# Query and key columns with d outer and head inner, and a second queue for the stores of the second half

### What is the reference?

```python
# layer 0: cross attention to the context, then the MLP
q = (layernorm(x) @ Wq)            # 16 heads x 16
k, v = layernorm(context) @ Wkv
x = x + softmax(q k^T * scale) v @ Wproj + bproj
x = x + gelu(layernorm(x) @ W1 + b1) @ W2 + b2
# layer 1: self attention, cross attention to the same context, MLP
h = layernorm(x);  x = x + mha(h, h, sa_wq, sa_bq, sa_wk, sa_bk, sa_wv, sa_bv, sa_wo, sa_bo)
h = layernorm(x);  x = x + mha(h, context, ca_wq, ...)
h = layernorm(x);  return x + gelu(h @ mlp_w1.T + mlp_b1) @ mlp_w2.T + mlp_b2
```

### What does the change do?

The host puts the columns of the weights for queries and keys of layer 0 and of layer 1's self attention, their biases, and the key half of Wkv in the order (block of 8 heads, d, head). A store then goes from partition to partition in the order of the scratch memory, and the rearrangement in the store falls away. Of the second half's queries (items 2 and 3) ScalarE issues the stores of parts 1 and 2, and after a wait for item 2's stores the loads of the first two stacks (heads 0 to 7); SyncE keeps the stores of part 3 and the loads of heads 8 to 15, which it now issues ahead of rows0(2). Other helpers are renamed, so that they take the engine as an argument.

```diff
@@ -1058,26 +1058,26 @@
                         ALU.mult).then_inc(C1["ouw"].sem, 1)
 
 
-        def sp_store(sp, ks, parts=range(3)):
+        def store(eng, ks, parts=range(3)):
 
             for t in parts:
                 part = ("part1", "part2", "part3")[t]
                 for k in ks:
                     _, _, m, _, n, _, dst = ITEMS[k]
-                    sp.wait_ge(*it[part].at(k + 1))
-                    sp.dma_start(dst[:, t, 8 * m:8 * m + 8, :].rearrange("d h n -> h d n"), QP[:, k % 4, t, 0:n]
+                    eng.wait_ge(*it[part].at(k + 1))
+                    eng.dma_start(dst[:, t, 8 * m:8 * m + 8, :], QP[:, k % 4, t, 0:n]
                                  ).then_inc(it[f"stored{k % 4}"].sem, 16)
 
-        def sp_stored(sp, k):
-            sp.wait_ge(*it[f"stored{k % 4}"].at(48 * (k // 4 + 1)))
-
-        def sp_load_q(sp, dst, src, sem, q, quads=1):
+        def stored(eng, k):
+            eng.wait_ge(*it[f"stored{k % 4}"].at(48 * (k // 4 + 1)))
+
+        def load_q(eng, dst, src, sem, q, quads=1):
 
             heads = slice(QUAD * q, QUAD * (q + quads))
             part = src[:, :, heads, :].rearrange("d t (o h) n -> (d t) o (h n)", o=1)
-            sp.dma_start(dst[0:6 * HD, heads, :].rearrange("p h n -> p (h n)"),
+            eng.dma_start(dst[0:6 * HD, heads, :].rearrange("p h n -> p (h n)"),
                          part.to_broadcast([3 * HD, 2, part.shape[2]])).then_inc(sem, 16)
-            sp.dma_start(dst[6 * HD:SK, heads, :], src[:, 0, heads, :]).then_inc(sem, 16)
+            eng.dma_start(dst[6 * HD:SK, heads, :], src[:, 0, heads, :]).then_inc(sem, 16)
 
         def sp_load_k(sp, dst, src, sem, h0, nh):
 
@@ -1086,6 +1086,11 @@
                 sp.dma_start(dst[g:6 * HD:2, h0:h0 + nh, :].rearrange("p h n -> p (h n)"),
                              part[:, g:g + 1, :].to_broadcast([HD, 3, part.shape[2]])).then_inc(sem, 16)
             sp.dma_start(dst[6 * HD:SK, h0:h0 + nh, :], src[:, 2, h0:h0 + nh, :]).then_inc(sem, 16)
+
+        def load_queries0(eng, j, m):
+            stored(eng, CT * j + m)
+            for q in (2 * m, 2 * m + 1):
+                load_q(eng, STK[:, j], q0_parts[j], stk[j][q][f"stk{q}_{j}"].sem, q)
 
         def sp_rows(sp, C, r, dst, n, used):
 
@@ -1111,7 +1116,7 @@
                 for t in range(3):
                     for m in range(CT):
                         sp.wait_ge(*cx[0]["c_p" + str(t + 1)].at(m + 1))
-                        sp.dma_start(kc_parts[:, t, 8 * m:8 * m + 8, :].rearrange("d h n -> h d n"),
+                        sp.dma_start(kc_parts[:, t, 8 * m:8 * m + 8, :],
                                      KP[:, m, t, :]).then_inc(cst["c_store"].sem, 16)
 
             def context_stack():
@@ -1120,25 +1125,22 @@
                 sp_load_k(sp, KSC, kc_parts, cst["c_stack"].sem, 0, HEADS)
 
             def queries0(j, m):
-                sp_stored(sp, CT * j + m)
-                for q in (2 * m, 2 * m + 1):
-                    sp_load_q(sp, STK[:, j], q0_parts[j], stk[j][q][f"stk{q}_{j}"].sem, q)
+                load_queries0(sp, j, m)
 
             def rows0(u):
                 j, q = divmod(u, NQ)
                 sp_rows(sp, C0, u, STK[SK:SKM, j, QUAD * q:QUAD * (q + 1), :].rearrange("p h n -> p (h n)"),
                         4 * TPC, C0.turn["rows", u] + 1)
             context_keys()
-            sp_store(sp, (0, 1))
+            store(sp, (0, 1))
             context_stack()
             queries0(0, 0)
             queries0(0, 1)
-            sp_store(sp, (2, 3))
+            store(sp, (2, 3), (2,))
             rows0(0)
             rows0(1)
-            queries0(1, 0)
+            queries0(1, 1)
             rows0(2)
-            queries0(1, 1)
             for u in range(3, C0.units):
                 rows0(u)
                 if u >= 4:
...
@@ -1369,6 +1371,17 @@
             act_split(act, A0[0])
             context_k(0, 6)
 
+            def parts_stored():
+
+                act_part1(act, 2)
+                store(act, (2,), (0,))
+                act_part1(act, 3)
+                act_part2(act, 2)
+                act_part2(act, 3)
+                store(act, (3,), (0,))
+                store(act, (2, 3), (1,))
+                load_queries0(act, 1, 0)
+
             def parts(ks):
                 for k in ks:
                     act_part1(act, k)
@@ -1377,7 +1390,7 @@
             parts((0, 1))
             join(act, A0[0], "xl")
             act_split(act, A0[1])
-            parts((2, 3))
+            parts_stored()
             for s in range(C0.steps):
                 act_cross_step(act, C0, s)
                 if s == 8:
@@ -1712,11 +1725,16 @@
         k, n = w.shape
         return w.reshape(k // P, P, n).transpose(1, 0, 2).reshape(P, -1, 512)
 
+    by_d = np.array([(8 * m + h) * HD + d for m in range(CT) for d in range(HD) for h in range(8)])
+
     weights = np.concatenate(
-        [blocks(a[l0 + n]) for n in ("Wq", "Wproj", "W1", "W2")]
-        + [blocks(a[l1 + n].T) for n in ("sa_wk", "sa_wq", "sa_wv", "sa_wo", "ca_wq", "ca_wo")], axis=1)
+        [blocks(a[l0 + "Wq"][:, by_d])] + [blocks(a[l0 + n]) for n in ("Wproj", "W1", "W2")]
+        + [blocks(a[l1 + n].T[:, by_d]) for n in ("sa_wk", "sa_wq")]
+        + [blocks(a[l1 + n].T) for n in ("sa_wv", "sa_wo", "ca_wq", "ca_wo")], axis=1)
     weights_mlp1 = np.concatenate([blocks(a[l1 + "mlp_w1"].T), blocks(a[l1 + "mlp_w2"].T)], axis=1)
-    weights_ctx = np.stack([a[l0 + "Wkv"], np.concatenate([a[l1 + "ca_wk"].T, a[l1 + "ca_wv"].T], axis=1)], axis=1)
+    wkv = a[l0 + "Wkv"]
+    wkv = np.concatenate([wkv[:, :D][:, by_d], wkv[:, D:]], axis=1)
+    weights_ctx = np.stack([wkv, np.concatenate([a[l1 + "ca_wk"].T, a[l1 + "ca_wv"].T], axis=1)], axis=1)
 
     named = {"l0_ln1_w": l0 + "ln1_w", "l0_ln1_b": l0 + "ln1_b", "l0_ln3_w": l0 + "ln3_w", "l0_ln3_b": l0 + "ln3_b",
              "l1_ln1_w": l1 + "ln1_g", "l1_ln1_b": l1 + "ln1_b", "l1_ln2_w": l1 + "ln2_g", "l1_ln2_b": l1 + "ln2_b",
@@ -1727,6 +1745,8 @@
     for name, (at, width) in COLS.items():
         if name in named:
             v = a[named[name]]
+            if name in ("sa_bq", "sa_bk"):
+                v = v[by_d]
             for i in range(width):
                 part = v[i * P:(i + 1) * P]
                 cols[:len(part), at + i] = part
```

More of the change, by code:

```diff
@@ L1159, in keys1 @@
             def keys1(c, k, m):
-                sp_stored(sp, k)
+                stored(sp, k)
                 sp_load_k(sp, STK[:, c], k1_parts[c], kst[c][m][f"stk{m}_{c}"].sem, 2 * QUAD * m, 2 * QUAD)
             def queries1(c, m):
-                sp_stored(sp, 5 + 2 * m)
-                sp_load_q(sp, QS[:, c], q1_parts, qst[c][m][f"qstk{m}_{c}"].sem, 2 * m, 2)
-            sp_store(sp, (4, 5))
+                stored(sp, 5 + 2 * m)
+                load_q(sp, QS[:, c], q1_parts, qst[c][m][f"qstk{m}_{c}"].sem, 2 * m, 2)
+            store(sp, (4, 5))
             keys1(0, 4, 0)
             queries1(0, 0)
-            sp_store(sp, (6, 7))
+            store(sp, (6, 7))
             keys1(0, 6, 1)
@@ L1178, in _ @@
             rows1(0)
-            sp_store(sp, (8, 9))
+            store(sp, (8, 9))
             rows1(1)
@@ L1184, in _ @@
             rows1(3)
-            sp_stored(sp, 6)
-            sp_stored(sp, 7)
+            stored(sp, 6)
+            stored(sp, 7)
             sp.dma_start(RAWM, wm_d).then_inc(ld["mlp1"], 16)
```

### What did one profiled run look like?

How to read it: one execution, slowest core, us unless ns; L and a number is a source line. 1 busy time by engine, 2 the same in 40 slices (tenths; PEclk the granted TensorE clock), 3 DMA queues, 4 the chain that set the end, 5 groups by cost and what they waited for, 6 DMA issues and landing times.

```text
span 280.5 us, 4846 instructions; the slowest of 8 cores (273.9 to 280.5 us)
## 1 busy us (share of the span) xinstructions
PE 242.4 (86%) x1740; PEld 162.5 (58%) x1740; DVE 153.0 (55%) x307; ACT 138.0 (49%) x266; POOL 111.0 (40%) x180
## 2 busy tenths in 40 slices
PE   7688456989996999999996796999999888899895
PEld 5466332444655898988894253644444444766494
DVE  3285262354565557474626876467775356773532
ACT  1515304376691447446741324578878721353162
POOL 5129656347063069943021212251397843000300
PEclk9979955599996899999999997999999999999999
DMA  6974867425200000000384942535300000000001
GB/s 155 277 267 136 206 206 150 124 78 155 77 0 13 3 2 0 0 1 4 86 194 102 238 101 90 132 101 181 154 3 3 3 0 0 2 2 0 0 4 37
DMA packets 11059, 23.06 MB, mean 82 GB/s; under 512 B 2670, under 2 KB 7867, under 8 KB 10331
## 3 DMA queue, kind: packets, MB, share of 16 engines
q1 hardware_dynamic: 11035, 22.75, 30.2%
HBM read 18.58 MB, written 3.92 MB: 80 GB/s over the span
## 4 chain that ended last, share of the span: by engine, by line
PE 51%; DMA 17%; DVE 10%; SPq 6%; ACT 5%; issue 5%; POOL 3%; DVEq 0%; ACTq 0%; POOLq 0%
DMA VWT<-weights 6%; PE PS L357 6%; PE PS L565 5%; PE PS L358 5%; PE PS L359 5%; PE PS L539 4%; PE PS L524 3%; DMA PARTS<-weights_mlp 3%; PE PS L481 3%; PE PS L456 3%; DMA QS<-q_parts 3%; DVE XTL L797 2%; DMA q_parts<-PARTS 2%; PE PS L409 2%; PE PS L408 2%
## 5 line engine op out<-in xcount | busy, mean ns | idle before, releaser
L737 ACT ACTIVATE PTG<-PS 128x512 f32<-128x512 f32 x64 | 34.8, 597 | 6.1 <-PE PS L539 5.8
L942 DVE TENSOR_REDUCE nmax<-PS 128x2 f32<-128x1024 f32 x25 | 30.4, 1221 | 11.6 <-PE PS L524 11.6
L823 DVE TENSOR_TENSOR GHL<-PTG,GHL 128x512 fp32r<-128x512 f32 (+1 forms) x24 | 17.3, 720 | 26.5 <-ACT GHL L687 26.5
L357 PE MATMUL PS<-XTH,WH 128*128 128x512 f32 (+1 forms) x72 | 27.7, 384 | 3.2 <-DVE XTL L797 3.2
L994 POOL TENSOR_SCALAR var_eps<-mv 128x4 f32<-128x4 f32 (+1 forms) x8 | 2.2, 269 | 68.9 <-DVE mv L772 68.9
L358 PE MATMUL PS<-XTH,WL 128*128 128x512 f32 (+1 forms) x72 | 26.4, 366 | 0.0
L359 PE MATMUL PS<-XTL,WH 128*128 128x512 f32 (+1 forms) x72 | 26.3, 366 | 0.0
L524 PE MATMUL PS<-STK,QS 112*128 112x512 bf16 x64 | 23.4, 389 | 3.2 <-DVE X L831 1.5
L539 PE MATMUL PS<-QS,STK 115*128 115x256 bf16 x128 | 23.7, 278 | 2.2 <-DVE nmax L942 2.1
L704 ACT ACTIVATE PTG<-PS 77x512 f32<-77x512 f32 x32 | 17.3, 591 | 13.0 <-PE PS L456 12.8
L871 DVE TENSOR_REDUCE nmax<-PS 128x8 f32<-128x616 f32 x16 | 12.4, 797 | 18.3 <-PE PS L470 17.9
(11 more groups left out here) (146 smaller groups left out, 529.8 us busy)
## 6 DMA issues: line engine op xcount, KB each, us to landing
STK<-q_parts SPq DMA_DIRECT2D x8, 384.0 KB, 5.1
STK<-k_parts SPq DMA_DIRECT2D x8, 384.0 KB, 5.2
VWT<-weights SPq DMA_DIRECT2D x4, 512.0 KB, 3.7
PARTS<-weights_mlp SPq DMA_DIRECT2D x1, 2048.0 KB, 8.2
VWT<-weights SPq DMA_DIRECT2D x1, 1792.0 KB, 16.5
q_parts<-PARTS SPq DMA_DIRECT2D x12, 128.0 KB
k_parts<-PARTS SPq DMA_DIRECT2D x12, 128.0 KB
QS<-q_parts SPq DMA_DIRECT2D x4, 384.0 KB, 7.5
```

The source lines that it names most:

```text
L357: nc.tensor.matmul(out, lh, rh, start=(k == 0), stop=False)
L737: nc.scalar.activation(PT[:, k % EXPS, :], PS[:, st_bank(s, e), :], ACT.Exp, scale=SCALE).then_inc(C1["exped"].sem, 1)
L942: nc.vector.tensor_reduce(nmax1[:, c, q, j:j + 2], PS[:, smax_bank(m):smax_bank(m) + 2, :], AX.X, ALU.max, negate=True).then_inc(C1["maxed ...
```

### How fast was the old version?

| | before |
|---|---|
| median of 3 runs | 284.28 us (282.4 to 284.67) |
| profiled execution: its time, its span | 282.3 us, 280.5 us |
| spans of the 8 cores | 273.9 to 280.5 us |
| busy: PE, DVE, ACT, POOL | 86%, 55%, 49%, 40% |
| chain: PE, DMA, DVE, SyncE's queue, ACT | 51%, 17%, 10%, 6%, 5% |
| DMA to landing: stacks from q_parts (8 of 384 KB) | 5.1 us median |
| stores to q_parts, k_parts: number, size | 12 and 12 of 128 KB, 6 of 64 KB |

### What happened to the run time?

The edit cost 0.98% of the run time.

The changed kernel takes 287.25 us (median of 4 runs, 286.33 to 288.93) against 284.17 us before. The ratio is 1.0098, with a 95% interval of 1.0055 to 1.0141: about 1% slower. Medians here are over all executions; ratios, mean spans and mean clocks leave out those in which the cores of one die ran more slowly at a lower clock (one of the four after the change).

A forecast was written before the change was run, and what follows sets the result against it. It took TensorE's waits for transfers at the start of layer 0's cross attention as the bound, behind SyncE's serial queue. Gains of 1.97 + 0.5 + 0.1, about 2.6 us, gave 281.7 us, range 279.0 to 284.2.

The forecast's parts named there:

- the last store, issued at about 34.1 us, lands near 38, and the loads go out then: Layer 0's cross attention, SyncE's queue: only part 3 left, landing near 38 us; loads land near 44 to 45.
- the stack of unit 4 is there before TensorE wants it, which takes away 1.97 us: Layer 0's cross attention: second-half query stack lands before TensorE wants it at 47.19 us, removing the 1.97 us wait.
- fewer stores ahead of the rows give back 0.5 us: Before TensorE's first scores: four fewer SyncE stores ahead of the rows of maxima return up to 0.5 of 3.03 us.
- the new order in memory shortens layer 1's stores, 0.1 us: Layer 1's chain: the new memory order may shorten stores such as one of 3.09 us, counted as 0.1 us.
- the gain carries on unchanged through a chain that TensorE holds: After layer 0's cross attention start: the summed gain of about 2.6 us should carry on, TensorE holding most of the chain.
- The rival named in the prediction: Layer 0's cross attention: queues share 16 DMA engines, stores still land at about 42, rows come later; about 285.5 us.
- Its other half: ScalarE, same rival: issues four loads until 44.6 us, so its exponentials, at 43.52 before, start over 1 us late.

### Why was the prediction wrong?

The main cause of the measured outcome is the stack loads on ScalarE's queue, with the order on SyncE's queue that came with them: 1.8 MB of loads now goes out ahead of unit 2's row of maxima, where it was 0.9 MB. With ScalarE's stores and loads alone, in the old column order, the kernel took 287.27 us, 1.3% more than before. With the new columns alone it took 284.44 us, a ratio of 1.0019 (0.9983 to 1.0056). Taking only the loads back from ScalarE, with their old order, brought the mean span of all cores from 281.99 to 279.05 us, which is where the new columns alone have it (279.06). The kernel before has 278.2 to 278.5 us, so the loads make up 2.9 us of the loss of 3.5, and ScalarE's four stores add nothing that shows.

What the loads do is make the small transfers late. TensorE can't score a unit before a 12 KB row of maxima has landed in its stack. In the changed kernel SyncE issues unit 2's row behind 896 KB of loads on its own queue, and 896 KB more are on their way from ScalarE's. On core 3 that row was issued at 45.91 us and TensorE waited for it until 52.84. With only the row put back ahead of SyncE's loads, it was issued at 46.22, TensorE used it at 51.26 without a wait, and the mean span fell by 2.2 us (standard errors 0.25 and 0.65). It isn't the place behind 896 KB alone: in the kernel before this row also went out behind four loads of 896 KB in all, at 45.60 on this core, and TensorE used it at 51.35 without a wait. But the other 896 KB went out only behind it there, from 46.44 us. The rest of what the loads cost is smaller (0.8 us of mean span, which its standard error of 0.7 nearly covers) and goes with unit 1's row: it went out on SyncE's queue in the middle of ScalarE's loads and took 5.97 us on core 0. It was late on 6 of 8 cores in the changed kernel, on 5 with unit 2's row put ahead, and on none once the loads were back on SyncE. The Trainium skill's page "DMA: Bandwidth & Descriptors" says in "Issuing engines are not separate DMA queues" that transfers started by different engines "will ultimately run on the same 16 DMA engines and interleave with each other". By that rule a second queue saves issue time and adds no room for transfers, and the trace agrees: on core 0 the two loads of 384 KB on the second queue took 5.7 us to land and SyncE's six a median of 6.9, where the eight of them had taken a median of 5.1.

The steps of the prediction, one by one:

- That the last store, issued at about 34.1 us, lands near 38, and the loads go out then. This step failed. The loads went out at 41.45 us on core 0, 0.82 us sooner than before and not 4. The stores of part 3 stayed on SyncE behind its eight load issues and went out at 35.12 to 36.3 us, and ScalarE's wait for them ended 6.3 us after 35.12, where the prediction gave a store 4 us although the one before had taken 6.34. The DMA engines were busy for 0.89 of the stretch from 30 to 40 us. The queue of issues had been taken for the bottleneck where the transfers were one too.
- That the stack of unit 4 is there before TensorE wants it, which takes away 1.97 us. The wait went on core 0, the time didn't: unit 4 started at 49.30 us against 49.16, since the row of unit 1 then ended last, with 2.19 us. This term was the largest of the forecast gain, and it brought nothing.
- That fewer stores ahead of the rows give back 0.5 us. The wait before the first scores did fall from 3.03 to 1.03 us, but TensorE had also begun later, at 36.26 us against 34.61, and the first scores started at 42.72 against 42.83. With the new columns alone, and all six stores on SyncE, that wait was 1.07 us too, so the fewer stores aren't what shortened it.
- That the new order in memory shortens layer 1's stores, 0.1 us. The direction was right in the place that was looked at: the stores of layer 1's keys landed in 2.3 us (median), where one had taken 3.09 and, with ScalarE's queue but the old columns, one took 3.07. The term left out the crowded start, where the context's six small stores delayed the loads of the context stack from 25.4 to 27.7 us. The two effects nearly cancel, for a ratio of 1.0019 with the columns alone.
- That the gain carries on unchanged through a chain that TensorE holds. No term stood for the clock. In 96 core spans of the kernel before, the span falls by 1.9 us for each 0.01 of mean granted clock (a straight line, 1.3 us scatter); the mean clock fell by 0.0094 with the change, so an estimate of 1.8 us of the 3.54 us of mean span goes with it. It is a correlation. That the late rows hold the clock back is not shown: with the loads back on SyncE the full clock came at 56.2 us (median of the cores) instead of 64.2, but on core 0 TensorE was free of such waits from 48.43 us after the change and from 49.16 before, and its clock came back 7 us later all the same. Filling the waits with idle matmuls raised the clock to 0.958, and the kernel was still 0.9% slower than before, the filler's own time included.
- The rival named in the prediction (the two queues share the DMA engines, and the rows come later) was right in its direction, with 285.5 us where 287.25 was measured, though it named neither the order of the small rows nor the clock. Its other half, exponentials that start over 1 us late because ScalarE was issuing, was smaller: 44.23 us against 43.52 on core 0.

Left open: what decides when TensorE's full clock comes back, and why the context's small stores land later in the new order. That each store now occupies more DMA engines is told below; that it therefore waits for the busiest of them is only argued. A late row doesn't need a second queue: with only the context's six stores in the new order and SyncE issuing everything, unit 3's row came late by 0.39 to 2.28 us on 5 of 8 cores, and that kernel took 287.96 us, a ratio of 1.0145. By the slowest core, putting the row back ahead of SyncE's loads is not shown to be faster than the change, only by the mean of all cores.

### What carries over to other kernels?

Before moving loads to a second queue, look for the small transfer that gates the next step, and list what is in flight, on either queue, when it is issued. Here 12 KB waited up to 8 us behind and beside 1.8 MB, and its place in the order was worth 2.2 us of mean span, where the second queue had sent its loads out 0.82 us sooner. A wait that ends with a transfer is worth its full length only if nothing else is due just behind it, and if TensorE's clock comes back no later for it; both are read from the rows after the wait.

### What did the runs show of the hardware?

- A store from 128 partitions whose DRAM side has 16 outer rows instead of 8 costs 8 more packets under 512 B: 48 for 6 stores, 288 for 36. The Trainium skill's page "DMA: Bandwidth & Descriptors", in "Why a DMA increments its semaphore by 16 and not by 1", has a transfer use the largest number of engines up to 16 that divides the slowest dimension of both sides, with one semaphore write from each engine. That makes 8 engines before and 16 after, and the trace agrees with its 8 more packets. The stores of layer 1's keys landed in 2.3 us (median), where one had taken 3.09, but those of the context, issued into the crowded start, held the next loads back by 2.3 us.
- TensorE's full clock came back anywhere from 45.7 to 60.5 us on the eight cores of one execution of the kernel before, and from 59.9 to 68.4 us after. The metric takes the slowest core, so such a spread decides it: with only the context's stores changed, the spans of the 8 cores ran from 276.0 to 286.1 us, and the two longest, 286.1 and 283.5 us, had the two lowest mean clocks, 0.920 and 0.922.
